# A gated convolution over pairs with an expert layer: the order of transposes and matmuls in the projections, and three staging buffers for the channel products

## The diff under test

In `project`, the matmuls of a row are split into the first tile and the other two, and the transposes of the row two later are issued between them. In `multiply`, `prod` gets three buffers with three semaphores; `hi`, `lo` and the PSUM tiles keep two, and the loops are written out over six channels where they were over two, with two such bodies ahead of the loop.

```diff
-            def projections(row):
+            def projections(row, tiles):
                 k = row.k
                 hi, lo = xT_hi[k % 2], xT_lo[k % 2]
-                pe.wait_ge(lo_done, row.number(1))
-                for t in range(T):
+                if tiles[0] == 0:
+                    pe.wait_ge(lo_done, row.number(1))
+                for t in tiles:
...
             def step(row):
+                if row.exists():
+                    projections(row, (0,))
                 if (row + AHEAD_T).exists():
                     transposes(row + AHEAD_T)
                 if row.exists():
-                    projections(row)
+                    projections(row, (1, 2))
...
     U = 2
+    DEEP = 3
+    BODY = U * DEEP
...
-        prod = sb("prod", [P, U, RT, N])
+        prod = sb("prod", [P, DEEP, RT, N])
...
-        stored = [sem(f"p2_stored{n}") for n in range(U)]
+        stored = [sem(f"p2_stored{n}") for n in range(DEEP)]
...
             def copy(ch):
                 act.wait_ge(summed, ch.number(1, RT))
-                after(act, stored[ch.k], ch.group(U) * 16)
-                act.activation(prod[:, ch.k, 0, :], ps[ch.k * RT][:], ACT.Copy).then_inc(copied_a, 1)
+                after(act, stored[ch.k % DEEP], ch.group(DEEP) * 16)
+                act.activation(prod[:, ch.k % DEEP, 0, :], ps[ch.k % U * RT][:], ACT.Copy).then_inc(copied_a, 1)
...
-            steps(act, step, C, U, 1)
-            for k in range(U):
-                act.wait_ge(stored[k], 16 * (C // U))
+            steps(act, step, C, BODY, 1, first=2)
+            for n in range(DEEP):
+                act.wait_ge(stored[n], 16 * len(range(n, C, DEEP)))
...
                     if r == 1:
-                        after(dve, stored[ch.k], ch.group(U) * 16)
-                    last = dve.tensor_copy(prod[:, ch.k, r, :], ps[ch.k * RT + r][:])
+                        after(dve, stored[ch.k % DEEP], ch.group(DEEP) * 16)
+                    last = dve.tensor_copy(prod[:, ch.k % DEEP, r, :], ps[ch.k % U * RT + r][:])
...
-            steps(pe, step, C, U, 0)
+            steps(pe, step, C, BODY, 0, first=2)
```

More of the change, by code:

```diff
@@ L574, in upper @@
             def upper(ch):
-                if ch.k == 0:
+                if ch.k % 2 == 0:
                     g = ch.number() // CW
@@ L581, in upper @@
                 for side in range(2):
-                    act.activation(hi[ch.k][:, side].rearrange("p t (i z) -> p (t i) z", z=2), part(ch, side), ACT.Copy).then_inc(hi_done, 1)
+                    act.activation(hi[ch.k % U][:, side].rearrange("p t (i z) -> p (t i) z", z=2), part(ch, side), ACT.Copy).then_inc(hi_done, 1)
             def copy(ch):
                 act.wait_ge(summed, ch.number(1, RT))
-                after(act, stored[ch.k], ch.group(U) * 16)
-                act.activation(prod[:, ch.k, 0, :], ps[ch.k * RT][:], ACT.Copy).then_inc(copied_a, 1)
+                after(act, stored[ch.k % DEEP], ch.group(DEEP) * 16)
+                act.activation(prod[:, ch.k % DEEP, 0, :], ps[ch.k % U * RT][:], ACT.Copy).then_inc(copied_a, 1)
             def store(ch):
@@ L592, in store @@
                 act.dma_start(prod_d[bass.ds(ch.number(), 1)].rearrange("c (r p) j -> p (c r) j", p=P),
-                              prod[:, ch.k]).then_inc(stored[ch.k], 16)
+                              prod[:, ch.k % DEEP]).then_inc(stored[ch.k % DEEP], 16)
             def step(ch):
@@ L613, in lower @@
                         after(dve, summed, ch.number(-RT, RT))
-                    dve.tensor_tensor(lo[ch.k][:, side].rearrange("p t (i z) -> p (t i) z", z=2), part(ch, side),
-                                      hi[ch.k][:, side].bitcast(F32).rearrange("p t (i z) -> p (t i) z", z=2),
+                    dve.tensor_tensor(lo[ch.k % U][:, side].rearrange("p t (i z) -> p (t i) z", z=2), part(ch, side),
+                                      hi[ch.k % U][:, side].bitcast(F32).rearrange("p t (i z) -> p (t i) z", z=2),
                                       ALU.subtract).then_inc(lo_done, 1)
@@ L630, in step @@
                     copy(ch)
-            steps(dve, step, C, U, 1)
+            steps(dve, step, C, BODY, 1, first=2)
         @block.tensor
@@ L638, in step @@
                     return
-                k = ch.k
+                k = ch.k % U
                 pe.wait_ge(lo_done, ch.number(2, 2))
```

## What the kernel has to compute

```python
xn = ln(ln(x))                                     # two normalisations of each token
left  = mask * (xn @ Wl + bl) * sigmoid(xn @ Wgl + bgl)
right = mask * (xn @ Wr + br) * sigmoid(xn @ Wgr + bgr)
gate  = sigmoid(xn @ Wg + bg)
out = einsum('bikc,bjkc->bijc', left, right)       # for each channel c a 384x384x384 product
x = x + (ln(out) @ Wo + bo) * gate
t = tokens(x)
t = t + expert_ffn(ln(t))                          # 64 experts, each over its 8 best tokens
```

## Where the time went without the edit

| | before |
|---|---|
| time, median of 3 runs | 3264.96 us (3261.99 to 3265.61) |
| the profiled execution's own time | 3269.12 us |
| its span | 3267.4 us |
| mean granted TensorE clock, as a share of full speed | 0.962 |
| PE busy | 2824.7 us, 86% |
| DVE busy | 2645.2 us, 81% |
| ACT busy | 2340.4 us, 72% |
| POOL busy | 1979.0 us, 61% |
| stores of `prod`, issue to landing | 128 of 576 KB, median 7.4 us |
| loads of `raw`, issue to landing | 96 of 1536 KB, median 8.2 us |

### One profiled run, no edit

The page is one execution under the profiler, slowest core; times in us unless marked ns, Lnnn a source line. Parts: engine busy times, 40 slices in busy tenths (PEclk is TensorE's granted clock), DMA queues, the critical chain, the costliest instruction groups (busy, mean ns, idle before and its releaser), DMA issues. The chain is left out here.

```text
span 3267.4 us, 78518 instructions
## 1 busy us (share of the span) xinstructions
PE 2824.7 (86%) x17591; PEld 2330.5 (71%) x17591; DVE 2645.2 (81%) x7714; ACT 2340.4 (72%) x5479; POOL 1979.0 (61%) x4474
## 2 busy tenths in 40 slices
PE   6999999999994889888988888888888888888835
PEld 4777777777773788888987776667676667666713
DVE  5888888888883566666665899999999999999952
ACT  5899999999993455545555888888888888888820
POOL 4777777777772000000000888888888888888861
PEclk8999999999997899999999999999999999999967
DMA  3877777777777888888985865555555556555536
GB/s 86 232 231 231 231 231 231 231 231 231 231 231 248 302 310 319 328 323 323 328 309 201 283 175 165 169 172 169 166 171 171 167 168 173 167 167 171 145 107 240
DMA packets 861513, 715.93 MB, mean 219 GB/s; under 512 B 19910, under 2 KB 807884, under 8 KB 849164
## 3 DMA queue, kind: packets, MB, share of 16 engines
q1 hardware_dynamic: 809740, 639.20, 63.5%
q10 hardware_dynamic: 51200, 75.51, 6.2%
q0 software_dynamic: 512, 0.53, 0.1%
HBM read 412.49 MB, written 302.25 MB: 219 GB/s over the span
## 5 line engine op out<-in xcount | busy, mean ns | idle before, releaser
L410 DVE SCALAR_TENSOR_TENSOR stage<-ps_w,mask_T,gates 128x256 f32 (+1 forms) x1152 | 489.4, 478 | 107.9 <-ACT gates L514 107.6
L614 DVE TENSOR_TENSOR lo<-raw,hi 128x1152 fp32r<-128x1152 f32 x256 | 336.2, 1355 | 211.9 <-ACT hi L582 138.2
L646 PE MATMUL ps_p<-hi 128*128 128x384 f32 x1152 | 403.6, 350 | 115.5 <-DVE lo L614 113.8
L870 ACT ACTIVATE xn<-x,x_shift,x_scale 128x128 f32<-128x128 f32 x1152 | 482.4, 490 | 16.1 <-DMA x<-in_x_dram 16.1
L478 PE MATMUL ps_w<-w_hi,xT_hi 128*128 128x512 f32 x1152 | 487.3, 423 | 0.0
L302 POOL TENSOR_TENSOR small<-small,minus_half 128x12 f32<-128x12 f32 x196 | 452.3, 2308 | 28.2 <-issue 0.4
L767 POOL MEMSET minus_half<- 128x12 f32 x1 | 0.1, 108 | 773.3 <-POOLq L532 773.3
L582 ACT ACTIVATE hi<-raw 128x1152 fp32r (+1 forms) x256 | 302.1, 1230 | 223.6 <-PE ps_p L650 166.0
L480 PE MATMUL ps_w<-w_hi,xT_lo 128*128 128x512 f32 x1152 | 456.6, 396 | 0.0
L479 PE MATMUL ps_w<-w_lo,xT_hi 128*128 128x512 f32 x1152 | 455.2, 395 | 0.0
L499 ACT ACTIVATE xn<-xin,small 128x128 f32<-128x128 f32 x960 | 411.0, 488 | 45.8 <-POOL small L444 37.8
(11 more groups left out here) (177 smaller groups left out, 6511.6 us busy)
## 6 DMA issues: line engine op xcount, KB each, us to landing
sides_scratch<-stage SPq DMA_DIRECT2D x144, 1024.0 KB, 6.7
raw<-sides_scratch SPq DMA_DIRECT2D x96, 1536.0 KB, 8.2
xin<-in_x_dram SPq DMA_DIRECT2D x192, 384.0 KB, 6.9
product_scratch<-prod ACTq DMA_DIRECT2D x128, 576.0 KB, 7.4
prodT<-product_scratch SPq DMA_DIRECT2D x192, 384.0 KB, 4.1
x<-in_x_dram SPq DMA_DIRECT2D x192, 384.0 KB, 4.7
out_dram<-x SPq DMA_DIRECT2D x192, 384.0 KB, 3.2
w_a<-in_L_ffn_weight_dram SPq DMA_DIRECT2D x8, 2048.0 KB, 13.0
```

Source lines behind the costliest of these rows:

```text
L410: dve.scalar_tensor_tensor(stage[:, bass.ds(buf, 1), t, :, :, ii // 2, :, ii % 2].rearrange("p b s g c -> p (b s g) c"), ps_w[tile][:, 0:2 ...
L646: pe.matmul(ps[k * RT + r][:], hi[k][:, 0, t, at], hi[k][:, 1, t, :], start=(t == 0), stop=False)
L870: last = act.activation(xn[:, pair.k % 2, h, t, :], xin[:, pair.k, h, t * C:(t + 1) * C], ACT.Identity, bias=x_shift[:, bass.ds(row, 1), t ...
```

## Timing with the edit

New time over old: 0.9774, so faster.

| | before, beside it | after |
|---|---|---|
| time, median of 4 runs | 3263.47 us | 3188.29 us (3184.61 to 3192.14) |
| ratio to before | | 0.9774, 95% interval 0.9753 to 0.9796 |
| span of the profiled execution | 3267.4 us | 3184.9 us |
| products, start of the first matmul to start of the last | 704.9 us | 626.5 us |
| projections, start of the first gating to start of the last | 975.0 us | 971.0 us |

The kernel became 75 us faster. Of the 82.5 us between the spans of the two profiled executions the products give 78.4 us.

What follows compares the result with a forecast made beforehand. It took TensorE to set the pace of the channel products but to be starved by late stores. About 53 us from the products and 0, give or take 8 us, from the projections gave 3212 us, range 3188 to 3246 us.

Steps and rivals of the forecast that it cites:

- The chain: Channel products: ScalarE waited 116.0 us in 500 at its copy for stores, delaying `hi`, `lo` and TensorE; most should go.
- The loads make the stores late: Channel products: idle time follows load bursts; TensorE is fed at 422 GB/s, then does only 50 matmuls in the next stretch.
- The most that it could give, 95 us: Channel products: 5.45 us for a channel against 4.71 us without idle time, over 128 channels, the most staging can return.
- The DMA won't allow the whole 95 us ... a bit over half: about 53 us: Channel products: at 4.71 us a channel needs 369 GB/s, a DMA share of 1.0, so the gain is about 53 us.
- part of the wait would turn into a wait for loads: Channel products: with the DMA share at 1.0, some of the wait for stores becomes a wait for the loads.
- Nothing from the projections: Projections: the wait after `xT_lo` moves to the first matmul and a row ends as before; 0, within 8 us.
- The feared exposed weight load, 30 us: Projections, in the slower rival: new order exposes about 0.08 us in each of 384 rows; over 0.2% slower had chance 0.06.

## Looking back

### Why the prediction was right, and one term of it too small

The main cause of the measured outcome is the third staging buffer, which took most of the wait for late stores out of the chain that feeds TensorE in the channel products. With the buffers and their longer loops, but the old order of the transposes, the kernel took 3197.15 us against 3269.95 us, ratio 0.9787; the whole change had 0.9774. ScalarE's wait for stores at its copy fell from 150.8 to 25.7 us, and the products from 704.9 to 626.5 us. The longer loop bodies that the third buffer needs aren't the main cause: with them and two buffers the kernel took 3267.64 us, in one run, and waited 160.6 us for stores.

The measured 3188.29 us stands 0.3 us inside the fast end of the predicted range, 3188 to 3246 us. The mechanism was right; that the time still fell inside the range was close to luck, for the reason in the fourth point.

- **The chain** (copy waits for the store two channels back, `hi` stands behind the copy, `lo` behind `hi`, TensorE behind `lo`): right. A 5.7 us wait at the copy ended in 3.9 us without a matmul.
- **The loads make the stores late**: right. With half of the bytes of the loads and still only two buffers the stores landed in 5.3 us instead of 7.4, and the products took 641.0 us.
- **The most that it could give, 95 us**: it holds, and is made of two parts that the prediction didn't tell apart. Of the 78 us that came, 51 were TensorE's idle time, and 27 were busy time, about 25 of them by a higher granted clock. Before, the clock fell to 0.50, its 1.2 GHz level, after idle times such as one of 3.9 us, and the stage had a mean of 0.96; now it is 1.00, the 2.4 GHz level. The Trainium skill, "TensorE: Matmul & The Clock Gate", section "HAM oscillation — how this bites in real kernels", describes the same: waits for a DMA let the clock fall, so that the work after them runs slowly too. This trace agrees, with a delay: after 3.9 us of idle time the first matmuls still ran at full speed, and then two windows of 1.5 us had clocks of 0.53 and 0.50.
- **"The DMA won't allow the whole 95 us ... a bit over half: about 53 us"**: this is the term that was mis-sized. 78 us came, so 17 of the 95 were lost, where the prediction took off 42. The forecast that part of the wait would turn into a wait for loads failed: the waits of the kernel after name no wait for them at all. The prediction's own figures spoke against halving. 319 GB/s at a share of 0.86 is 371 GB/s at a full share, and at that a channel of 1.74 MB takes 4.69 us, which allows nearly everything. The DMA then carried 363 GB/s in the steady state. The Trainium skill, "Perfetto Trace Analysis", section "Roofline", gives a single trn2 core about 435 GB/s through its 16 DMA engines. These traces come near it in bursts only: 422 GB/s over 11 us; windows of 1.5 us reach 439 GB/s, a little above that figure.
- **What kept the last part back** was not a wait for loads but the chain from one channel's matmuls over `hi` and `lo` to the matmuls two channels later, in the loop. In the 20 channels that are written out a channel takes 4.68 us, at a DMA share of up to 0.97; in the 108 of the loop `hi` and `lo` start some tenths of a microsecond later behind what they wait for, and a channel takes 4.92 us. That is 26 us over the 108, all that the products still take beyond 4.68 us for a channel but for the slow first one. (It is more than the 17 us above because the prediction's 5.45 and 4.71 us for a channel are 5.51 and 4.68 us in the trace of the whole stage.) Two further runs fit. With half of the load bytes the DMA moved 242 GB/s and the products stayed at 627.3 us. With half of each `lo` left out in the loop, which shortens the chain, channels of the loop ran at 4.68 us too, but waits for stores of up to 5.7 us came back and the products took 629.8 us. So a second floor, late stores, lies nearly as high; no run took away both.
- **Nothing from the projections**: right. The new order of the transposes alone gave 3270.1 us against 3269.95 us, ratio 1.0005 (0.9993 to 1.0017). The wait for `xT_lo` moved from the transposes to the first matmul. The feared exposed weight load, 30 us, shows in part: the first matmul of each tile took 440 ns on average, 423 before, or 19 us over the stage. But the stage didn't grow by it: it took 971.0 us, against 975.0 us.

### What to carry to other kernels

When an engine waits for a store, look at how late a store comes in the worst stretch, beside the loads of the next group, and not at the median landing. Here the waits were 2.6 us on average and 6.1 us at the most, and one more buffer, worth a channel of about 5 us, took away most of them. Such a buffer can give more than TensorE's idle time, where the clock falls behind the gaps. Size a limit from the rows before taking it off: 371 GB/s at a full share and 1.74 MB in a channel came nearer than a rough half. Where a kernel has the same work written out and in a loop, compare the two in one trace: here that showed the floor that was left. Moving work between two places of an in-order queue was worth nothing here, because the wait that ends last stands in front of both.

### What the runs showed of the hardware

- After an idle time of 3.9 us TensorE first ran at full speed, and only 1.3 us after its restart the matmuls slowed, from 0.17 us to 0.32 us from start to start; 1.5 us windows then had granted clocks of 0.53, 0.50 and 0.83 before 1.00 came back. So the price of this gap stood after it.
- The landing time of the same 576 KB store went with the load on the DMA: a median of 5.3 us at about 240 GB/s, 7.4 us at about 320 and 8.4 us at about 360.
- The same operations start later in the loop than written out: in the kernel after, `hi` a median of 0.35 us behind the modelled end of the matmul that it waits for, against 0.07 us, and `lo` 0.40 us behind the first half of `hi`, against 0.03 us. The cause isn't shown.
- The projections took about 971 us in some executions and about 975 us in others, with either order of the transposes. A difference of 4 us between two single traces is no finding here.
